# Where GpSimd splits the down weights, and when two spare blocks of rows are written, in a graph-attention and mixture-of-experts kernel

## What was changed

POOL splits the down weights of all eight experts in one run, before its first add. Before, experts 0 to 3 were split ahead of the first add, 4 and 5 between the adds of the first blocks, 6 and 7 after the adds of the third. Two writes of fixed spare rows (the last block of `regions` and the spare rows of the output) are issued in the third step of part A's loop instead of behind the eight writes at its end.

```diff
                 if isinstance(i, int) and i == 3:
 
+                    sp.wait_ge(S["a_const"], 1)
+                    sp.dma_start(regions[E * REG:E * REG + BT, :].rearrange("(t p) d -> p t d", p=P), zero_rows[:]).then_inc(S["padded"], 16)
+                    sp.dma_start(out[T:T + BT, :].rearrange("(t p) d -> p t d", p=P), zero_rows[:, :, 0:D]).then_inc(S["padded"], 16)
                     sp.wait_ge(S["s_split"], 3)
...
                         sp.dma_start(regions[bass.ds(first, BT), :].rearrange("(t p) d -> p t d", p=P), zero_rows[:]).then_inc(S["padded"], 16)
-                    sp.dma_start(regions[E * REG:E * REG + BT, :].rearrange("(t p) d -> p t d", p=P), zero_rows[:]).then_inc(S["padded"], 16)
-                    sp.dma_start(out[T:T + BT, :].rearrange("(t p) d -> p t d", p=P), zero_rows[:, :, 0:D]).then_inc(S["padded"], 16)
...
             def body(j, slot):
-                if isinstance(j, int) and 0 <= j + 2 < E - 2:
-                    split_down(j + 2)
                 if not inside(j - 1, NB):
                     return
...
-            split_down(0)
+            for e in range(E):
+                split_down(e)
             for par in range(2):
                 pool.wait_ge(stored[par], through(NG - 2 + par, par, 16))
             for j in range(-1, 4):
                 body(j, j % 8)
-            for e in range(6, E):
-                split_down(e)
```

## What the kernel has to compute

```python
def _L0_ffn_ref(x, gate_w, w1, w2, sg_gate, sg_up, sg_down):   # x: 8192 tokens x 256
    ...
    logits = xf @ gate_w.T * SCALE
    topk_w, idx = jax.lax.top_k(logits, TOP_K)                 # 2 of 8 experts
    topk_w = jax.nn.softmax(topk_w, axis=-1)
    comb = jnp.zeros((n, E), dtype=xf.dtype).at[jnp.arange(n)[:, None], idx].add(topk_w)
    h = jax.nn.silu(jnp.einsum('td,ehd->teh', xf, w1))         # w1: 8 x 512 x 256
    eo = jnp.einsum('teh,edh->ted', h, w2)                     # w2: 8 x 256 x 512
    routed = jnp.einsum('te,ted->td', comb, eo)
    shared = jax.nn.silu(xf @ sg_gate.T) * (xf @ sg_up.T) @ sg_down.T
    return (routed + shared).reshape(b, s_len, d)

x = x + _L0_gnn_ref(_layernorm(x, axis=-1), adj, L0_gnn_W, L0_gnn_a)
x = x + _L0_ffn_ref(_layernorm(x, axis=-1), ...)
```

## Baseline

| | value |
|---|---|
| median of 3 runs | 955.41 us |
| profiled execution: time; span | 959.24 us; 957.5 us |
| PE busy | 880.5 us (92%) |
| DVE busy | 662.4 us (69%) |
| POOL busy | 473.0 us (49%) |
| POOL adds to the output, 142 | mean 1592 ns each, median 3.9 us from issue to landing |
| chain that ended last | PE 45% of the span, in three lines of part B |
| barrier between the parts | near 496.5 us of the span |

### One profiled run, no edit

One profiled execution on the slowest core, in us unless ns is written; L12 is line 12 of the kernel. 1 busy time (PEld: TensorE's weight loads), 2 busy tenths in 40 slices (PEclk: granted clock), 3 DMA queues, 4 the chain that ended last, 5 costly groups with the idle time before them and its releaser, 6 DMA issues. The chain is left out here.

```text
span 957.5 us, 21145 instructions
## 1 busy us (share of the span) xinstructions
PE 880.5 (92%) x6224; PEld 810.9 (85%) x6225; DVE 662.4 (69%) x1473; ACT 501.1 (52%) x830; POOL 473.0 (49%) x441
## 2 busy tenths in 40 slices
PE   5579999998999999999968999999999999999993
PEld 3468888887888888887858999999999999999993
DVE  5676778876678877776567966666666666666661
ACT  1444545554545554454425666666666666666651
POOL 3215444445444445444446976555555555555554
PEclk9779999999999999999998999999999999999997
DMA  8122732332332331112276366555555555554543
GB/s 290 62 77 68 281 102 90 107 118 74 99 102 87 105 96 58 56 68 70 90 206 216 50 114 106 88 84 87 85 88 89 89 89 89 89 89 84 92 55 37
DMA packets 79334, 96.39 MB, mean 101 GB/s; under 512 B 15280, under 2 KB 70832, under 8 KB 79152
## 3 DMA queue, kind: packets, MB, share of 16 engines
q1 hardware_dynamic: 52688, 59.74, 21.4%
q0 software_dynamic: 26592, 36.00, 20.6%
HBM read 48.63 MB, written 47.07 MB: 100 GB/s over the span
## 5 line engine op out<-in xcount | busy, mean ns | idle before, releaser
L1266 POOL DMA_INDIRECT out_rows<-y_sb,rows x142 | 226.1, 1592 | 191.7 <-DVE y_sb L1369 143.3
L394 POOL DMA_INDIRECT regions<-xn,scatter_row x128 | 129.7, 1013 | 87.9 <-DVEq L45 43.9
L1300 ACT ACTIVATE hid<-ps_H 128x512 f32<-128x512 f32 x142 | 84.9, 598 | 166.4 <-PE ps_H L1397 164.3
L1337 DVE TENSOR_TENSOR hT_lo<-hid,hT_hi 128x512 fp32r<-128x512 f32 x142 | 109.5, 771 | 83.2 <-ACT hT_hi L1307 83.0
L1419 PE MATMUL ps_Y<-w_hi,hT_hi 128*128 x568 | 165.2, 291 | 0.9 <-DVE y_sb L1369 0.8
L1397 PE MATMUL ps_H<-xT_hi,up_hi 128*128 128x256 f32 x568 | 160.2, 282 | 4.2 <-DVE xT_lo L1354 4.2
L1397 PE MATMUL ps_H<-xT_hi,up_lo 128*128 128x256 f32 x568 | 159.7, 281 | 0.0
L1419 PE MATMUL ps_Y<-w_lo,hT_hi 128*128 x568 | 159.4, 281 | 0.0
L1419 PE MATMUL ps_Y<-w_hi,hT_lo 128*128 x568 | 159.4, 281 | 0.0
L1397 PE MATMUL ps_H<-xT_lo,up_hi 128*128 128x256 f32 x568 | 159.4, 281 | 0.0
L1397 PEld LDWEIGHTS ps_H<-xT_hi,up_hi 128*128 128x128 f32 x568 | 107.7, 190 | 5.1 <-DVE xT_lo L1354 5.1
(11 more groups left out here) (193 smaller groups left out, 2035.0 us busy)
## 6 DMA issues: line engine op xcount, KB each, us to landing
rows<-regions SPq DMA_DIRECT2D x71, 265.0 KB
xT_sb<-in_x_cols SPq DMA_DIRECT2D x16, 512.0 KB
x_sb<-in_x SPq DMA_DIRECT2D x16, 512.0 KB
out_rows<-x SPq DMA_DIRECT2D x16, 512.0 KB
up_raw<-in_experts SPq DMA_DIRECT2D x8, 512.0 KB, 8.4
w_lo<-in_experts SPq DMA_DIRECT2D x7, 512.0 KB, 6.8
regions<-zero_rows SPq DMA_DIRECT2D x9, 265.0 KB
out_rows<-y_sb,rows POOLq DMA_INDIRECT x142, 3.9
```

The costliest lines, as they stand in the source:

```text
L394: pool.indirect_dma_start(out=regions, out_offset=bass.IndirectOffsetOnAxis(ap=scatter_row[:, par, c:c + 1], axis=0), in_=xn2[:, slot, c % ...
L1266: pool.indirect_dma_start(out=out, out_offset=bass.IndirectOffsetOnAxis(ap=rows[:, slot, t, D + E:DX].bitcast(U32), axis=0), in_=y_sb[:, s ...
L1300: act.activation(hid[:, ks], ps_H[:, ks], ACT.Silu).then_inc(S["silu_ready"], 1)
L1337: dve.tensor_tensor(hT_lo[:, par, ks], hid[:, ks], hT_hi[:, par, ks].bitcast(F32), ALU.subtract).then_inc(S["hlo_ready"], 1)
```

## On the chip

New time over old: 1.0073, so slower.

The changed kernel took 962.24 us (median of 3 runs, 962.02 to 962.71) against 955.41 us before (953.6 to 956.74): a ratio of 1.0073, 95% interval [1.0052, 1.0093]. It is 6.8 us slower. The profiled execution of the kernel before was a slow one of its own spread (959.24 us against its median of 955.41), that of the changed kernel an ordinary one (962.02 us); so the two spans, 957.5 and 960.3 us, differ by 2.8 us, less than the medians, and the traces are compared stretch by stretch.

A forecast was written before the change was run, and what follows sets the result against it. The prediction took PE to bound part B, where a stall is never won back. Its terms, 4.5 minus 0.6 us, gave about 4 us and 959.4 us; it predicted 959.3 us, between 956.0 and 962.5.

The forecast's parts named there:

- the sum: Whole kernel: 4.5 us of delay minus 0.6 us returned, about 4 us slower.
- That PE bounds the second part, and that a stall there is never won back: Part B: PE is busy without a gap from about 520 us to the end except 0.6 us; stalls stay lost.
- That the spare rows bring nothing: Barrier between the parts: it waits for DVE's last result and its store, not spare rows; moving them gains nothing.
- That the first block's adds come near 539 us and DVE's third result waits for them some 6 us, with 2 us of slack at PE: Start of part B: adds issued near 539 us instead of 525, so roughly 4 us of delay reach PE.
- The sum then used 4.5: Start of part B: the sum entered 4.5 us of delay, where roughly 4 us were said to reach PE.
- That POOL needs under 6 us for a block's adds and their landing, and so keeps pace: Part B after the splits: POOL takes under 6 us for a block's adds and their landing, so it keeps pace.
- That crowded splits would hold PE by 3 to 4 us, but overlap the same delay and add nothing: 518 to 536 us: splits slow DVE's subtractions, holding PE 3 to 4 us, not added to the late adds' delay.
- the two terms of the forecast: Start of part B: 4.5 us from late adds, and 3 to 4 us from crowded splits, counted as overlapping.
- the 0.6 us returned: Part B after the splits: DVE is freer than before, which returns 0.6 us.
- On VectorE beside a split: Start of part B: DVE's subtraction takes 2.88 us beside a split and 0.68 us alone.

## Looking back

### Why the prediction was right or wrong

The measured cause: GpSimd's run of eight splits ahead of its first add costs about 6.8 us (962.24 against 955.41 us). With the splits moved alone the kernel took 961.37 us, with the spare rows moved alone 955.04 us. Two effects make the loss. One is that of late adds: VectorE writes a result only when the adds of the block two before are issued. When its first eleven results needed only the adds of the block four before, which never held it, the changed kernel fell to 959.14 us, 3.1 us less. The other is VectorE slowed beside splits that follow each other without a pause: the kernel before with the same relaxed wait took 954.25 us, so those 959.14 us are still 4.9 us more, and VectorE waits for no add in them. Blocks are counted from 0 below.

**Direction and range held.** The forecast was 959.3 us between 956.0 and 962.5, slower with a chance of 0.60; 962.24 us is inside by 0.3 us. The loss was forecast as about 4 us and measured as 6.8. It was the width of the range that held the result and not the sum: the steps that missed, told below, all made the sum too small.

**That PE bounds the second part, and that a stall there is never won back: right in the main.** The changed kernel's lag was 5.6 us at block 8 (of 71), 5.2 us at block 10 and 4.6 us at block 24, with PE busy without a gap in between. From block 10 to the last result the profiled executions differ by 1.8 us in the changed kernel's favour (358.9 against 360.7 us): PE did 864 matmuls from 600 to 700 us where the kernel before did 859, at full clock in both. The kernel with the spare rows alone also shows 360.7, but the kernel before with the relaxed wait shows 358.9; no run says why, and it stays open.

**That the spare rows bring nothing: right.** Their DMAs were done before the barrier was reached, as the idle DMA engines from 495 to 496 us said; moved alone they gave a ratio of 1.0004, with a 95% interval of 0.2% to either side.

**That the first block's adds come near 539 us and DVE's third result waits for them some 6 us, with 2 us of slack at PE: the wait was one step further on.** The first add did start at 537.48 us. But the third result (block 2) waited only 0.54 us, as the counter it looks at is raised when POOL's sequencer hands the adds over, before the engine has done with the split in front. The one that waited was the fourth, 5.34 us: it needs the second block's adds, and these start only when the first block's have landed, 3.2 us after POOL's row of the last of them ends. The size was near: PE's gap was 3.75 us, where 4 us were forecast. (The sum then used 4.5 us without a reason.)

**That POOL needs under 6 us for a block's adds and their landing, and so keeps pace: this step failed.** The first three rounds of adds started 7.4 and 6.7 us apart, longer than PE's 6 us for a block. So the fifth result waited too, 2.81 us.

**That crowded splits would hold PE by 3 to 4 us, but overlap the same delay and add nothing: this step failed.** In the changed kernel PE stands for 1.24 us at 521.9 and again at 529.5 us, when DVE is slow beside splits and hasn't waited for an add; the late adds hold PE from 542.5 us. If the crowding had been hidden in the lateness, or the other way round, taking one of them out would have changed little. But with no add waited for the crowding still cost 4.9 us; and with the four later splits moved to later blocks and the first add merely held back, lateness still cost 3.7 us (966.76 against 963.04 us). Together these make 8.6 us, where the changed kernel is 6.8 us above the kernel before and 8.0 us above that kernel with the relaxed wait. But the held-back add started 4.4 us earlier than the changed kernel's, so lateness of the full size may cost more alone: a part may overlap, and how large it is at equal delay wasn't measured. Adding the two terms of the forecast, 4.5 and 3 to 4 us, less the 0.6 us returned, would have given 7 to 8 us.

**A term was missing: the clock.** Behind the 3.75 us gap PE's granted clock was 0.53 and then 0.61 of full speed over 2 us each, mostly the lower of its two levels (1.2 GHz), and a product that takes 2.7 us took 4.5. The forecast counted a gap as its own length; this one cost 1.8 us more. The Trainium skill, in "TensorE: Matmul & The Clock Gate", section "What's actually happening", has the slow clock as the resting state, which activity lifts. The trace agrees, with 0.53 and 0.61 of full clock right behind the gap.

**That 0.6 us would be returned: right, but small.** PE had no wait between 555 and 600 us, and the wait of 0.6 us that the kernel before had at 547 us is gone.

**On VectorE beside a split** the forecast had read the rows rightly (2.88 us against 0.68) and drawn too little from them. The subtraction with both inputs in SBUF is slowed, 0.68 to as much as 2.9 us, and 1.2 to 3.4 for the larger one; the subtraction that reads one input from PSUM stays at 0.68 us beside the same splits. The Trainium skill has that distinction in "GPSIMD Engine Reference", section "Specifications": GpSimd shares its SBUF interfaces with VectorE and contends with VectorE instructions that have two SBUF inputs. The trace agrees. The change doesn't raise the sum of it (201.8 us before and 200.0 us after for the two kinds of subtraction with both inputs in SBUF); it takes away the pauses between splits. From 510 to 535 us DVE was busy for all 25 us in the changed kernel with the relaxed wait, and for 22.5 us in the kernel before with that wait.

### What to carry to other kernels

GpSimd elementwise work isn't free because GpSimd has slack. Its price is what it adds to VectorE's instructions with two SBUF inputs. With the four later splits moved behind the adds of blocks 10, 12, 14 and 16, one at a time, each cost about 1.9 us with the clock (7.5 us for four), and the kernel took 963.04 us. Near the start the same four cost less: block 10 came at 81.2 us with none of them yet run, at 83.1 to 85.0 us with them between the first adds, and at 87.1 us with them crowded and no add waited for. That is 2 to 4 us, 6 us and 7.5 us, from one execution of each kernel; why the first place is the cheapest wasn't tried. Ask which engine has no slack to be slowed.

When two delays hit the same bound engine a few microseconds apart, don't take the one to be hidden in the other unless a trace shows it; here the lateness cost 3.1 us beside the crowding and 3.7 us without it. And follow a late producer through the whole handshake (handed over, landed, next one handed over), with the length of a round against that of a block: the result that waits is the one behind the second round.

### What the runs showed of the hardware that was not expected

- Gaps much shorter than 3.75 us were followed by a lower clock of PE. With the first add held back a gap of 1.85 us was followed by a granted clock of 0.66 over 5 us, and later one of 1.88 us by 0.66 from 620 to 625 us; with four splits moved to later blocks a gap of 1.98 us was followed by 0.73 from 590 to 595 us. Gaps of 1.59 and 1.69 us in that same kernel, and two of 1.24 us, 7.6 us apart, in the changed kernel, were followed by full clock. What else decides it isn't shown.
- A semaphore that POOL raises behind an indirect DMA is seen before the DMA's row on POOL begins: DVE's result for block 2 started at 535.63 us, and the adds it waited for are shown from 537.48 us on.
- One kernel spreads widely: 27 runs of the kernel before lie between 951.8 and 960.1 us, and in the profiled executions of all kernels the barrier's place alone (POOL's first split behind it) varies from 493.3 to 497.1 us, though part A does the same work but for the place of two spare-row writes.
